# Stage 1 of a fused attention and wavelet block: row tiles in pairs, every tile multiplied as plain fp32

**Profiler page.** One profiled execution on the slowest core, in us unless ns is written; L12 is line 12 of the kernel. 1 busy time (PEld: TensorE's weight loads), 2 busy tenths in 40 slices (PEclk: granted clock), 3 DMA queues, 4 the chain that ended last, 5 costly groups with the idle time before them and its releaser, 6 DMA issues.

```text
span 832.3 us, 11714 instructions; the slowest of 8 cores (819.3 to 832.3 us)
## 1 busy us (share of the span) xinstructions
PE 696.7 (84%) x4555; PEld 657.1 (79%) x4555; DVE 652.0 (78%) x823; ACT 383.0 (46%) x520; POOL 418.2 (50%) x151
## 2 busy tenths in 40 slices
PE   1767888878697789999999899989999998997730
PEld 0656777767577689999999899989999997997620
DVE  6899999999999684756556667676767565999998
ACT  2233434343443555565555357545755524853430
POOL 2846765564775553645444444444444410355654
PEclk9989998898999999999999999999999998999975
DMA  8534323241424344546461824283426108276633
GB/s 239 162 117 127 109 81 112 78 127 64 126 87 167 127 146 171 186 148 198 166 204 50 283 108 160 115 271 130 156 109 221 65 1 273 106 254 236 220 145 126
DMA packets 72502, 124.25 MB, mean 149 GB/s; under 512 B 2736, under 2 KB 63296, under 8 KB 69376
## 3 DMA queue, kind: packets, MB, share of 16 engines
q1 hardware_dynamic: 72448, 123.51, 43.8%
HBM read 97.26 MB, written 26.23 MB: 148 GB/s over the span
## 4 chain that ended last, share of the span: by engine, by line
PE 57%; DVE 33%; DMA 5%; issue 3%; POOL 1%; ACT 0%; DVEq 0%; SPq 0%; POOLq 0%
PE psum L1371 38%; DVE pairs L900 9%; PE psum L1280 9%; DVE tile_max L630 9%; DVE row_lo L614 4%; PE psum L1285 4%; DMA load_ring<-in_x_keys 3%; DVE result L906 2%; PE psum L1424 2%; PE psum L1311 1%; DVE load_ring L703 1%; PE psum L1257 1%; DMA early_rows<-in_x_rows 1%; PE psum L1265 1%; DMA sig_all<-sig_scratch 1%
## 5 line engine op out<-in xcount | busy, mean ns | idle before, releaser
L973 POOL TENSOR_TENSOR key_lo<-load_ring,key_hi 128x1024 fp32r<-128x1024 f32 (+1 forms) x57 | 109.3, 1936 | 185.1 <-ACT key_hi L1084 185.1
L1371 PE MATMUL psum<-vq_hi,key_hi 128*128 128x258 f32 x380 | 108.4, 285 | 1.1 <-ACT key_maxT L1048 1.1
L1371 PE MATMUL psum<-vq_hi,key_lo 128*128 128x258 f32 x380 | 107.9, 284 | 0.0
L1371 PE MATMUL psum<-vq_lo,key_hi 128*128 128x258 f32 x380 | 107.8, 284 | 0.0
L1371 PE MATMUL psum<-o_hi,g_hi 128*128 128x320 f32 x320 | 103.4, 323 | 0.0
L762 DVE RECIPROCAL attn_inv<-psum 128x2 f32<-128x2 f32 x100 | 17.1, 171 | 109.4 <-PE psum L1371 109.3
L1371 PE MATMUL psum<-o_lo,g_hi 128*128 128x320 f32 x320 | 100.0, 313 | 0.0
L1371 PE MATMUL psum<-o_hi,g_lo 128*128 128x320 f32 x320 | 99.7, 312 | 0.0
L979 POOL TENSOR_TENSOR o_lo<-out,o_hi 128x1280 fp32r<-128x1280 f32 x20 | 76.7, 3834 | 27.8 <-ACT o_hi L1092 27.8
L766 DVE SCALAR_TENSOR_TENSOR out<-psum,attn_inv,out 128x256 f32<-128x256 f32 x200 | 87.6, 480 | 3.7 <-DVE attn_inv L762 0.2
L1371 PE MATMUL psum<-fused_split,p_hi 128*128 128x320 f32 x320 | 73.9, 320 | 11.8 <-ACT comp L1217 11.8
(11 more groups left out here) (185 smaller groups left out, 2010.3 us busy)
## 6 DMA issues: line engine op xcount, KB each, us to landing
out<-in_x_pos SPq DMA_DIRECT2D x20, 1280.0 KB, 6.9
load_ring<-in_x_keys SPq DMA_DIRECT2D x20, 1280.0 KB, 6.9
load_ring<-in_x_rows SPq DMA_DIRECT2D x10, 1280.0 KB, 7.4
y_scratch<-y_out SPq DMA_DIRECT2D x20, 640.0 KB, 3.0
out<-result SPq DMA_DIRECT2D x19, 640.0 KB, 3.4
load_ring<-y_scratch SPq DMA_DIRECT2D x6, 1280.0 KB, 7.4
late_rows<-in_x_rows SPq DMA_DIRECT2D x5, 1280.0 KB, 7.2
early_rows<-in_x_rows SPq DMA_DIRECT2D x4, 1280.0 KB, 7.2
```

Of the source, the lines that this page charges most:

```text
L973: pool.tensor_tensor(piece_of(by_place(key_lo_of(s)), n), piece_of(slot4(s % 2), n), piece_of(by_place(key_hi_of(s)), n).bitcast(F32), ALU ...
L1371: last = pe.matmul(dst, a, x, start=(n == 0), stop=(n == 3 * len(pairs_) - 1))
```

**Timings so far.**

| | before |
|---|---|
| time, median of 3 (lowest to highest) | 835.46 us (835.4 to 836.13) |
| span of the profiled execution, slowest core | 832.3 us |
| spans of the 8 cores | 819.3 to 832.3 us |
| busy share over the span: PE, DVE, ACT, POOL | 84%, 78%, 46%, 50% |
| chain that ended last: PE, DVE, DMA | 57%, 33%, 5% |
| of the chain: DVE tile_max L630, PE psum L1280, DVE row_lo L614, PE psum L1285 | 9%, 9%, 4%, 4% |
| load of one chunk of rows, issue to landing | 7.2 to 7.4 us |

**Task.**

```python
v = x.reshape(B, C, N)
key_sm = jax.nn.softmax(v, axis=1)
q_sm = jax.nn.softmax(v, axis=2)
vq = jnp.einsum('bcn,bdn->bcd', v, q_sm)          # stage 1
out = jnp.einsum('bcn,bcd->bnd', key_sm, vq)      # stage 2 from here
out = gamma * out.reshape(B, C, H, W) + x
y = jnp.einsum('bchw,oc->bohw', out, conv_w) + conv_b[None, :, None, None]
# then Haar transform, 1x1 convolution, spatial and channel gates,
# 1x1 projection, inverse Haar transform, + y
```

**Change tried.** The ten row tiles of a chunk are stored as five pairs: `[pair, channel, 2]`, so that the two rows' values of one channel are neighbours. The host lays out `x_rows` to match, and `expo` and `m_row` have the same form. The high and low parts, their eight buffers, semaphores and instructions are gone, and all ten tiles go through the plain fp32 matmul, whose two operands are now read at every second element.

```diff
-            last_expo = sb("last_expo", [P, TILES, C], F32, area)
+            last_expo = sb("last_expo", [P, PAIRS, C, 2], F32, area)
+            m_row = [sb(f"m_row{k}", [P, C, 2], F32, area) for k in range(2)]
...
-            expo = [sb(f"expo{k}", [P, TILES, C], F32, area) for k in range(EXPOS - 1)] + [last_expo]
+            expo = [sb(f"expo{k}", [P, PAIRS, C, 2], F32, area) for k in range(EXPOS - 1)] + [last_expo]
...
+        def in_pairs(tile):
+            return tile[:].rearrange("p a c -> p (a c)").rearrange("p (k c i) -> p k c i", k=PAIRS, i=2)
+
+        rows = [in_pairs(tile) for tile in (early_rows, *load_ring, late_rows)]
+
+        def x_rows_of(s, first=0, end=PAIRS):
+            return rows[s % SLOTS][:, first:end, 0:C, :]
+
+        def by_channel(pairs_):
+            return pairs_.rearrange("p k c i -> p c k i")
+
+        def m_row_over(s, n):
+            return m_row[s % 2][:].rearrange("p (a c) i -> p a c i", a=1).broadcast_to([P, n, C, 2])
...
-            def low_rows(s):
-                n = split_tiles(s)
-                if n:
-                    dve.wait_ge(row_hi_ready, splits(s))
-                    dve.tensor_tensor(row_lo[s % 2][:, 0:n, 0:C], x_rows_of(s, TILES - n),
-                                      row_hi[s % 2][:, 0:n, 0:C].bitcast(F32), ALU.subtract).then_inc(row_lo_ready, 1)
...
-                dve.tensor_reduce(tile_max[:], x_rows_of(s).rearrange("p r c -> p c r"), AX.X, ALU.max).then_inc(
-                    tile_max_ready, 1)
+                dve.tensor_reduce(tile_max[:], by_channel(x_rows_of(s)), AX.XY, ALU.max).then_inc(tile_max_ready, 1)
...
-                dve.tensor_reduce(key_max[:, s, :], x_rows_of(s), AX.X, ALU.max).then_inc(keymax_ready, 1)
+                dve.tensor_reduce(key_max[:, s, :].rearrange("p (k i) -> p k i", i=2),
+                                  x_rows_of(s).rearrange("p k c i -> p k i c"), AX.X, ALU.max).then_inc(keymax_ready, 1)
...
-                act.activation(m_row[s % 2][:], m_bank[:, 0:C], ACT.Copy).then_inc(m_row_ready, 1)
+                act.activation(m_row[s % 2][:], m_bank[:, 0:C].rearrange("p (c i) -> p c i", i=1).broadcast_to([P, C, 2]),
+                               ACT.Copy).then_inc(m_row_ready, 1)
...
             def product_tiles(s, first, end):
                 for r in range(first, end):
-                    n = r - (TILES - split_tiles(s))
-                    if n == 0:
-                        pe.wait_ge(row_lo_ready, splits(s))
-                        pe.wait_ge(expo_lo_ready, splits(s))
+                    k, i = r // 2, r % 2
                     for t in range(CT):
-                        cols = slice(t * P, (t + 1) * P)
-                        if n < 0:
-
-                            width = C + 2 if r == 0 else C + 1
-                            last = pe.matmul(chunk_bank[s % 2][t][:, 0:width], expo[s % EXPOS][:, r, cols],
-                                             rows[s % SLOTS][:, r, 0:width], start=(r == 0), stop=(r == TILES - 1))
-                        else:
-                            k = s % 2
-                            for e, x in ((expo_hi, row_hi), (expo_hi, row_lo), (expo_lo, row_hi)):
-                                last = pe.matmul(chunk_bank[k][t][:, 0:C + 2], e[k][:, n, cols], x[k][:, n, :], start=False,
-                                                 stop=(r == TILES - 1 and e is expo_lo))
+                        last = pe.matmul(chunk_bank[s % 2][t][:, 0:C + 1],
+                                         expo[s % EXPOS][:, k, t * P:(t + 1) * P, i],
+                                         rows[s % SLOTS][:, k, 0:C + 1, i], start=(r == 0), stop=(r == TILES - 1))
```

More of the change, by code:

```diff
@@ L39 @@
 TILES = JC * CT
+PAIRS = TILES // 2
 SLOTS = 4
 EXPOS = 3
-SPLIT_TILES = 4
-SPLIT_TILES_OF = {0: 0, 1: 0, **{s: SPLIT_TILES // 2 for s in range(2, 5)}}
+FIRST_PAIRS = 2
 PIECES = 3
@@ L55 @@
 GATE_PIECE_AT = {8: 0, 12: 1, 16: 2}
-HELP = {0: 4, 1: 4}
+HELP = {0: 2, 1: 2}
 FOLD_AT = {0: (0, 1), 1: (2, 3), 2: (4,), 3: (5,), 4: (6,)}
@@ L162, in build @@
         with ExitStack() as area:
-            expo = [sb(f"expo{k}", [P, TILES, C], F32, area) for k in range(EXPOS - 1)] + [last_expo]
+            expo = [sb(f"expo{k}", [P, PAIRS, C, 2], F32, area) for k in range(EXPOS - 1)] + [last_expo]
             late_rows = sb("late_rows", [P, TILES, C + 2], F32, area)
             tile_max = sb("tile_max", [P, C], F32, area)
-            m_row = [sb(f"m_row{k}", [P, C], F32, area) for k in range(2)]
             vqT = sb("vqT", [P, CT, C + 1], F32, area)
@@ L260, in build @@
         expo_ready = sem("expo_ready")
[L261 to L264, removed]
         product_done = sem("product_done")
@@ L442, in _, with flat @@
             tiled = "(t p) o -> p t o"
+            def flat(pairs_):
+                return pairs_.rearrange("p k c i -> p k (c i)")
             def load_rows(s):
-                sp.dma_start(x_rows_of(s), x_rows[s]).then_inc(rows_loaded[s % SLOTS], 16)
+                sp.dma_start(flat(x_rows_of(s)), x_rows[s]).then_inc(rows_loaded[s % SLOTS], 16)
             for dst, src in ((vec[:], vectors), (ident[:], identity)):
                 sp.dma_start(dst, src).then_inc(small_loaded, 16)
-            sp.dma_start(x_rows_of(0, 0, TILES // 2), x_rows[0][:, 0:TILES // 2]).then_inc(first_rows_loaded, 16)
-            sp.dma_start(x_rows_of(0, TILES // 2), x_rows[0][:, TILES // 2:TILES]).then_inc(rows_loaded[0], 16)
+            sp.dma_start(flat(x_rows_of(0, 0, FIRST_PAIRS)), x_rows[0][:, 0:FIRST_PAIRS]).then_inc(first_rows_loaded, 16)
+            sp.dma_start(flat(x_rows_of(0, FIRST_PAIRS)), x_rows[0][:, FIRST_PAIRS:PAIRS]).then_inc(rows_loaded[0], 16)
             load_rows(1)
@@ L572, in _ @@
                 dve.memset(small[:, 12 + 2 * t:14 + 2 * t], 1.0 - t).then_inc(reset, 1)
-            dve.memset(load_ring[0][:, :, C:C + 2], 1.0).then_inc(reset, 1)
-            dve.memset(load_ring[1][:, :, C:C + 2], 1.0).then_inc(reset, 1)
+            dve.memset(rows[1][:, :, C:C + 2, :], 1.0).then_inc(reset, 1)
+            dve.memset(rows[2][:, :, C:C + 2, :], 1.0).then_inc(reset, 1)
             dve.memset(mapsT[:], 0.0).then_inc(reset, 1)
@@ L582, in _ @@
                 dve.tensor_copy(vq_lo[:, t, C:C + 2], small[:, 14:16])
[L583 to L586, removed]
             dve.wait_ge(small_loaded, 32)
@@ L621, in first_tile_maxima @@
                     dve.wait_ge(semaphore, 16)
-                    dve.tensor_reduce(first_max[:, n, :], x_rows_of(0, n * TILES // 2, (n + 1) * TILES // 2).rearrange(
-                        "p r c -> p c r"), AX.X, ALU.max).then_inc(first_max_ready, 1)
+                    part = x_rows_of(0, FIRST_PAIRS) if n else x_rows_of(0, 0, FIRST_PAIRS)
+                    dve.tensor_reduce(first_max[:, n, :], by_channel(part), AX.XY, ALU.max).then_inc(first_max_ready, 1)
                 dve.wait_ge(first_max_ready, 2)
@@ L648, in help_shift @@
                 n = HELP[s]
-                dve.tensor_tensor(expo[s % EXPOS][:, 0:n], x_rows_of(s, 0, n), m_row[s % 2][:].rearrange(
-                    "p (a c) -> p a c", a=1).broadcast_to([P, n, C]), ALU.subtract).then_inc(helped, 1)
+                dve.tensor_tensor(expo[s % EXPOS][:, 0:n], x_rows_of(s, 0, n), m_row_over(s, n), ALU.subtract).then_inc(
+                    helped, 1)
             def key_maxima(s):
-                dve.tensor_reduce(key_max[:, s, :], x_rows_of(s), AX.X, ALU.max).then_inc(keymax_ready, 1)
+                dve.tensor_reduce(key_max[:, s, :].rearrange("p (k i) -> p k i", i=2),
+                                  x_rows_of(s).rearrange("p k c i -> p k i c"), AX.X, ALU.max).then_inc(keymax_ready, 1)
             def split_maxima(g):
@@ L718, in _ @@
                     key_maxima(S - 2)
-                low_rows(s + 1)
                 if s + 3 < S:
@@ L730, in _ @@
             split_maxima(1)
-            low_rows(S - 1)
             merge(S - 2)
@@ L927, in _ @@
         def _(pool):
-            for tile in (early_rows, late_rows):
-                pool.memset(tile[:, :, C:C + 2], 1.0).then_inc(ones_ready, 1)
+            for k in (0, 3):
+                pool.memset(rows[k][:, :, C:C + 2, :], 1.0).then_inc(ones_ready, 1)
             def fold(n):
@@ L945, in fold @@
                     pool.tensor_tensor(w_lo[:], wt[:], w_hi[:].bitcast(F32), ALU.subtract).then_inc(folded, 1)
[L948 to L953, removed]
             for s in range(S):
@@ L960, in _ @@
                 first = HELP.get(s, 0)
[L961 to L964, removed]
+                pool.tensor_tensor(expo[s % EXPOS][:, first:PAIRS], x_rows_of(s, first), m_row_over(s, PAIRS - first),
+                                   ALU.subtract).then_inc(shifted, 1)
                 for n in FOLD_AT.get(s, ()):
                     fold(n)
-            low_expo(S - 1)
             def low_keys(s):
@@ L1026, in exponentials @@
                 act.wait_ge(shifted, s + 1)
[L1027 to L1043, removed]
```

(12 more changed lines are left out.)

**Effect.** The edit saved 6.6% of the run time.

| | before | after |
|---|---|---|
| time, runs of the first session that are compared | 834.77 to 836.13 us | 779.56 and 783.17 us |
| ratio to before | | 0.9343, 95% interval 0.929 to 0.9396 |
| span of the profiled execution | 832.3 us | 780.4 us |
| end of stage 1 (start of the reciprocal of the softmax sums) | 280.7 us | 225.0 us |
| from there to the end | 551.6 us | 555.4 us |

The kernel is 6.6% faster, 55 us. The whole gain lies in stage 1, which ends 55.7 us earlier; what follows it took 3.8 us longer.

A forecast was written before the change was run, and what follows sets the result against it. VectorE bound stage 1 and TensorE would become the bound: 192 us for twenty chunks, 8 for folded weights, a start near 21 and 5 to 12 for delays end it near 228 instead of 270; 835.5 - 43 = 792 us, range 777 to 812.

The forecast's parts named there:

- 12.9 us of work in a chunk of 13 us: Stage 1, VectorE before the change: its own work of 12.9 us explains chunks passing about every 13 us.
- the mean of 3.5 us: Stage 1, VectorE: low part of the rows, 3.5 us a chunk on average, removed by the change.
- The faster maximum: Stage 1, VectorE: tile maximum reading two neighbours at a time, about 3 us instead of 4.9 us.
- TensorE as the new bound: Stage 1: TensorE needs 9.6 us a chunk against VectorE's 7.5, or 9.4 if the maximum gains nothing.
- ten tiles at 8.8 us and four small transposes at 0.8 us: Stage 1, TensorE: about 0.88 us per plain tile, with the transposes 9.6 us a chunk, 192 us for twenty.
- The fear that reads at every second element halve the pace: Stage 1, TensorE: 1.8 us a tile, 18.4 a chunk, kernel about 960 us; chance of any slowdown 0.05.
- the last product then ends near 228 instead of 270 us: End of stage 1: last product about 43 us earlier, the whole forecast gain.
- near 21: Start of stage 1: first product starts near 21 us, including a first maximum earlier by some 2 us.
- The term of 5 to 12 us for late loads and a clock below full: Stage 1: row loads of 7 us issued late, or a lower clock after a stall, may add 5 to 12 us.
- Nothing behind it changes: After stage 1's last product: the rest of the kernel keeps its time.
- GpSimd was said only to lose work: Stage 1: GpSimd and ScalarE only lose work, except some 0.2 us on ScalarE for the doubled maximum row.
- the rival of late loads and half-clock stretches: Stage 1: a milder loss at each chunk, 11.5 us a chunk and 815 us in all; no separate chance given.

**Why the prediction was right.**

**What bounded stage 1.** The prediction said VectorE, with 12.9 us of work in a chunk of 13 us. That is right, and the main cause of the result is one item of it, the subtraction `row_lo` that makes the low part of the rows. With that instruction alone left out of the kernel before, the kernel took 776.1 to 778.0 us, where the unchanged kernel before took 836.5 to 848.9 us on the same chip and the changed kernel 777.7 to 781.1 us. Stage 1 ended at 223.8 us there, at 280.7 us before and at 225.0 us after the change. The split matmuls and the parts made by ScalarE and GpSimd stayed in that kernel, so they did not hold stage 1 up. In the profile before, the subtraction kept VectorE for 57.4 us of stage 1 (first row, this instruction alone: window, length, VectorE busy), and TensorE waited 36.8 us for the tile maximum, VectorE's next work (second row: 60 to 258 us, in total, times, longest). In the changed kernel TensorE waited for nothing from 60 to 210 us.
```profile
40.00:281.00 241.00, 57.43 (x18) 0.89 0.34 109
...
PE psum L1257 <- DVE tile_max L630: 36.8, 8, 5.4
```

**Why it cost 3.5 us.** The prediction took the mean of 3.5 us for VectorE's own work and did not ask what made it. The sum was right, but two thirds of this term was waiting for GpSimd. The profile before shows its spread and two cases:
```profile
L614 DVE TENSOR_TENSOR row_lo<-load_ring,row_hi x9: 1216/4493/6231, 46.7 to 260.6; 128x1024 fp32r<-128x1024 f32 x8, 128x512 fp32r<-128x512 f32 x1
...
120.51 5.21 POOL L961 TENSOR_TENSOR expo<-load_ring,m_row 128x2560 f32<-128x2560 f32 x1 [1.08 <-ACT m_row L1017]
122.30 4.51 DVE L614 TENSOR_TENSOR row_lo<-early_rows,row_hi 128x1024 fp32r<-128x1024 f32 x1
125.68 3.37 POOL L952 TENSOR_TENSOR expo_lo<-last_expo,expo_hi 128x1024 fp32r<-128x1024 f32 x1
...
135.86 1.22 DVE L614 TENSOR_TENSOR row_lo<-load_ring,row_hi 128x1024 fp32r<-128x1024 f32 x1
136.78 5.38 POOL L961 TENSOR_TENSOR expo<-load_ring,m_row 128x2560 f32<-128x2560 f32 x1 [7.74 <-ACT m_row L1017]
```
Started ahead of GpSimd's subtraction it takes 1.22 us. Started after it, it takes 4.51 us and ends 1.09 us after GpSimd does (126.81 against 125.72 us). Ten of the 18 started during GpSimd's subtraction. The eight of full size among them ended 1.08 to 1.09 us after it, the two of half size 0.54 and 0.55 us after it. The other eight did not start during it, and all are short. GpSimd's next instruction, `expo_lo`, took 3.35 to 3.40 us at full size where `row_lo` still had to run, and 2.36 to 2.40 us where it had not. So one stands still until the other is done. At 1.22 us each (0.68 for the three of half size, in the chunks with two split tiles) the 18 subtractions would be 20 us; the other 37 of 57.4 us are such waiting, by this estimate. The Trainium skill, SBUF — State Buffer, "Who interferes with whom", says that a VectorE instruction with two SBUF inputs contends with a GpSimd instruction that reads SBUF, and calls their shared ports an exclusive lock. The trace agrees, with these times. No run here took GpSimd's work away or moved `row_lo` ahead of it, so the waiting is read from the times and not isolated by an experiment.

**The faster maximum.** Expected about 3 us, measured 2.82. That it comes from neighbouring reads is shown: with the same reduction and the two neighbours in the outer loop it took 4.83 us. The Trainium skill, Advanced Engine Details and Errata, "SBUF Cachelines", has 16-byte lines that need two hits each to hide the latency of the memory. For VectorE the trace agrees: 2.82 us with two neighbours a line, and 2.81 us for the key maxima at every second element. For the total it mattered little: with the slow reads in the changed kernel it took 784.5 to 786.2 us, and plain tiles in the old layout, with the 4.9 us maximum, took 782.3 to 782.7 us. The changed kernel took 777.7 to 783.2 us, but not side by side with these two.

**TensorE as the new bound.** Expected 9.6 us a chunk, measured 9.57. That TensorE sets this pace is shown by leaving one tile of ten out of the changed kernel, after which a chunk took 8.74 us. The close number is partly luck, as two misses cancel. The prediction priced ten tiles at 8.8 us and four small transposes at 0.8 us; they took 9.15 and 0.42 us. It had the tile at the pace of the old layout (0.87 us there, 0.91 to 0.92 in pairs). The fear that reads at every second element halve the pace was wrong for plain fp32 (1.84 us for two tiles against 1.74) but right for the fp32r matmuls that the change removed. With the pairs and the split tiles together, their spacing went from 0.12 to 0.235 us, and the kernel took 845.3 to 855.2 us against 832.5 to 844.4 for the kernel before on that chip, no gain at all.

**Where the size was off.** The predicted time was 792 us and the measured ones 779.6 and 783.2, within the range, with a gain of 55 us where 43 was forecast. The mis-sized term is the baseline of the sum, "the last product then ends near 228 instead of 270 us". 270 us was the end of the last product but one:
```profile
279.81 0.87 DVE L674 SCALAR_TENSOR_TENSOR vqT<-vqT,rescale,psum 128x257 f32<-128x257 f32 x2
```
Before the change the last product's merge began at 279.81 us, so 10 of the 12 us were lost in reading the chain. After the change it began at 224.1 us, 4 us ahead of the 228 forecast, mostly because the first product started at 18.1 us and not near 21. The term of 5 to 12 us for late loads and a clock below full came to some 6.7 us, which is what 18.1 + 20 x 9.57 us and 7.7 us for the folded weights leave up to the end of the last product at 223.9 us; the granted clock was 1.00 up to 210 us. "Nothing behind it changes" was right to 4 us, which went the other way (551.6 and 555.4 us). Of the 6 us by which the pairs end stage 1 earlier than plain tiles in the old layout, no more than a part is seen in the time. Two smaller steps missed too. GpSimd was said only to lose work, but its subtraction over pairs takes 5.7 us instead of 5.2. And the rival of late loads and half-clock stretches, 11.5 us a chunk, adds up by the prediction's own terms (230 + 8 + 21 us) to a last product that ends at 259 us, so to 824 us in all and not 815.

**What to carry to other kernels.**

Before an instruction's mean is taken as its cost, look at its shortest and longest. Here a spread from 1.2 to 6.2 us for one shape was a wait for another engine, and moving or dropping that instruction may do more than speeding up the rest (moving it was not tried here). A layout that helps one engine's read has to be priced on every engine that reads it, by data type; here pairs took the maximum from 4.9 to 2.8 us, added 6% to plain fp32 matmuls and, in the kernel that kept them, doubled the spacing of the fp32r ones. A plain matmul can cost TensorE more than a split one and still make the kernel faster, when TensorE has slack and the engines that make the high and low parts have none.

**What the runs showed of the hardware.**

- An fp32r matmul of 258 columns whose weights and moving columns are read at every second fp32 element passes every 0.235 us instead of every 0.12 us; plain fp32 matmuls of 257 columns lose only 6% (1.84 against 1.74 us for four). Whether the weights or the moving columns slow it was not separated. By the rule of two hits on a 16-byte line (the Trainium skill, Advanced Engine Details and Errata, "SBUF Cachelines") both would be unharmed, so the measurement decides: it holds for VectorE's reads here and not for TensorE's fp32r ones.
- TensorE's granted clock was lower after it had stood idle. In the kernel before, after a wait of 3.66 us for VectorE, four plain matmuls took 3.43 us instead of 1.74, the lower of the two levels. With the waits gone the granted clock of the same stretch, 160 to 210 us, rose from 0.85 to 1.00.
```profile
131.67 0.69 PE L1257 MATMUL psum<-ident,tile_max 128*128 128x128 f32 x2 [3.66 <-DVE tile_max L630]
...
132.36 3.43 PE psum L1280 x8
```
- ScalarE writes the doubled maximum row in 0.60 us instead of 0.38, and GpSimd's subtraction over pairs takes 5.7 us instead of 5.2, neither on the chain from 48 to 210 us.
